# The attention stage: the value matmuls of an item before its row-maximum jobs

## The diff under test

In the loop over the items, the value matmuls of item i - 3 are issued right behind the scores of item i, ahead of the row-maximum jobs (in the last head: ahead of the projection). Nothing else differs; the programs of the other engines are the same.

```diff
         for h in range(H):
             for i in range(N2):
                 scores(h, i)
+                if i >= 3:
+                    values(h, i - 3)
+                elif h >= 1:
+                    values(h - 1, N2 - 3 + i)
                 if h + 1 < H:
                     for n in _jobs_at(i):
                         maxima(h + 1, n)
...
                     project(tt)
                     if tt >= 2:
                         transposes(tt - 2)
-                if i >= 3:
-                    values(h, i - 3)
-                elif h >= 1:
-                    values(h - 1, N2 - 3 + i)
```

## The computation

```python
qkv = x @ W_attn + b_attn                       # x is 4 x 4096 x 1024, 16 heads of 64
att = einsum('bqhd,bkhd->bhqk', q, k) * scale / temperature
att = att + slopes[h] * (pos_k - pos_q)         # causal: -inf above the diagonal
w = softmax(att, axis=-1)
y = einsum('bhqk,bkhd->bqhd', w, v)
x = layernorm(x + (y @ W_proj + b_proj))
h = silu(lin(x, w1)) * lin(x, w2)               # 1024 -> 4096
h = gelu(lin(h, h1)); h = gelu(lin(h, h2))      # 4096 -> 4096, twice
x = layernorm(x + lin(h, w3))                   # 4096 -> 1024
```

## Where the time went without the edit

| | before |
|---|---|
| time, median of 2 runs | 3770.64 us (3765.66 to 3775.62) |
| profiled execution, its own time | 3770.67 us |
| span of the profiled core (core 0), mean granted clock | 3768.8 us, 0.973 |
| spans of the other cores, their clocks | 3690.6 to 3720.4 us, 0.987 to 0.994 |
| PE, DVE, ACT, POOL busy | 3649.5, 1014.0, 1019.5, 258.2 us |
| granted clock of core 0, 900 to 1000 us; 800 to 900 us | 1.00; 0.74 |

### Its profile

The page is one execution under the profiler, slowest core; times in us unless marked ns, Lnnn a source line. Parts: engine busy times, 40 slices in busy tenths (PEclk is TensorE's granted clock), DMA queues, the critical chain, the costliest instruction groups (busy, mean ns, idle before and its releaser), DMA issues.

```text
span 3768.8 us, 48253 instructions; the slowest of 8 cores (3690.6 to 3768.8 us)
## 1 busy us (share of the span) xinstructions
PE 3649.5 (97%) x17055; PEld 1684.1 (45%) x17360; DVE 1014.0 (27%) x1509; ACT 1019.5 (27%) x1733; POOL 258.2 (7%) x342
## 2 busy tenths in 40 slices
PE   7998999999998899999999999999999999999998
PEld 3444444444444344444444444444444444444443
DVE  0067777757765652000000000052200000000005
ACT  2403777657767422111011011002110110110100
POOL 1001111101111210000000000000000000000000
PEclk9999999869979999999999999999999999999999
DMA  9413111001111444444444444444444444444452
GB/s 174 113 44 65 22 30 29 20 17 30 30 18 34 122 107 97 77 79 78 88 84 75 79 78 78 88 120 84 79 79 77 72 87 90 78 79 74 72 100 73
DMA packets 85698, 275.21 MB, mean 73 GB/s; under 512 B 26208, under 2 KB 46944, under 8 KB 61024
## 3 DMA queue, kind: packets, MB, share of 16 engines
q0 software_dynamic: 38560, 216.02, 32.0%
q1 hardware_dynamic: 46912, 56.09, 5.2%
HBM read 443.72 MB, written 29.49 MB: 126 GB/s over the span
## 4 chain that ended last, share of the span: by engine, by line
PE 91%; DMA 3%; issue 2%; DVE 2%; ACT 1%; POOL 0%; SPq 0%; DVEq 0%; ACTq 0%; POOLq 0%
PE ps L404 47%; PE ps L274 6%; PE ps L242 6%; PE ps L260 6%; PE ps L371 6%; PE ps L377 6%; PE ps L226 4%; PE ps L424 3%; PE ps L313 3%; PE ps L415 3%; PE ps L290 1%; DVE Mcols L475 1%; DMA rs<-yst 1%; ACT yst L597 1%; DMA Q_scr<-kst 1%
## 5 line engine op out<-in xcount | busy, mean ns | idle before, releaser
L404 PE MATMUL ps<-b_buf,wring 128*128 128x512 bf16 x4014 | 880.1, 379 | 4.3
L404 PE MATMUL ps<-a_buf,wring 128*128 128x512 bf16 x4014 | 880.1, 379 | 4.3
L620 ACT ACTIVATE PT<-ps 128x512 bf16<-128x512 f32 (+1 forms) x1152 | 630.0, 591 | 419.4 <-PE ps L274 254.8
L475 DVE TENSOR_REDUCE Mcols<-ps 128x1 f32<-128x1024 f32 (+3 forms) x640 | 669.9, 1085 | 187.8 <-PE ps L242 182.0
L404 PEld LDWEIGHTS ps<-a_buf,wring 128*128 128x128 bf16 x4096 | 400.8, 98 | 483.3
L404 PEld LDWEIGHTS ps<-b_buf,wring 128*128 128x128 bf16 x4096 | 400.8, 98 | 483.3
L560 DVE SCALAR_TENSOR_TENSOR silu_t<-ps,w3s_bc 128x512 f32<-128x512 f32 x32 | 20.5, 683 | 1876.3 <-PE ps L415 1874.4
L274 PE MATMUL ps<-Qh,Kh 72*128 72x512 bf16 (+3 forms) x1280 | 470.6, 378 | 15.4 <-ACT yst L597 5.3
L260 PE MATMUL ps<-PT,V_sb 128*65 128x512 bf16 (+6 forms) x1234 | 443.6, 377 | 27.5 <-ACT yst L597 26.4
L242 PE MATMUL ps<-Kh,Qh 72*128 72x512 bf16 (+3 forms) x1344 | 391.9, 368 | 11.6 <-DMA Qh<-qrows 5.6
L665 ACT ACTIVATE a_buf<-ps,scales 128x512 bf16<-128x512 f32 x128 | 87.9, 687 | 796.1 <-PE ps L404 796.1
(11 more groups left out here) (75 smaller groups left out, 1493.3 us busy)
## 6 DMA issues: line engine op xcount, KB each, us to landing
wring<-h1t POOLq DMA_DIRECT2D x64, 1024.0 KB, 8.1
wring<-h2t POOLq DMA_DIRECT2D x64, 1024.0 KB, 8.1
wring<-w12t POOLq DMA_DIRECT2D x32, 1024.0 KB, 8.2
b_buf<-w3t POOLq DMA_DIRECT2D x12, 1024.0 KB, 19.1
K_scr<-kst SPq DMA_DIRECT2D x8, 1024.0 KB, 10.8
Kh<-K_scr POOLq DMA_DIRECT2D x16, 512.0 KB, 5.2
rb<-vec_scr SPq DMA_DIRECT2D x64, 128.0 KB, 3.4
z<-x_own SPq DMA_DIRECT2D x16, 512.0 KB, 4.2
```

What stands on the lines that cost most here:

```text
L404: mm = e.matmul(bank(k % 8), wring[n % NRING][:, c, :], src, start=(c == 0), stop=(c == 31))
L475: e.reduce_max(Mcols[:, j, ch:ch + 1], psum[0:128, 512 * b0:512 * b0 + width], axis=AX.X).then_inc(S["p1mx"], 1)
L620: e.activation(PT[idx % NPT][:, 0:width], bank(idx % 3, n=width), ACT.Exp).then_inc(S["ex"], 1)
```

## On the chip

The edit cost 0.82% of the run time.

| | before | after |
|---|---|---|
| time, median | 3768.04 us (26 runs, 3719.93 to 4022.48) | 3812.64 us (27 runs, 3760.31 to 4337.69) |
| ratio to before | 1 | 1.0082, 95% interval 1.0044 to 1.0121 |
| profiled core, span, mean clock | core 0, 3768.8 us, 0.973 | core 3, 3759.7 us, 0.983 |
| core 1, span, mean clock | 3706.0 us, 0.993 | 3724.3 us, 0.993 |
| PE, DVE, ACT, POOL busy, profiled core | 3649.5, 1014.0, 1019.5, 258.2 us | 3631.8, 1008.7, 1017.3, 258.4 us |

The change makes the kernel slower by 0.8%, about 31 us (0.0082 x 3768). The medians hold executions in which a whole die ran at a lower clock, so the ratio, which leaves them out, is the number to use.

The account below looks back on a forecast made before the run. TensorE's order of work was taken to set the pace in the heads, VectorE close behind. A loss of 1.1 us per head, 16 us at most, was taken as 10, the last head returning about 1: 3780 us, between 3755 and 3810.

Parts of the forecast that it names:

- Each of the three waits grows by a job's time, 0.44 us, 1.3 us a head.: Bank 3 copy at items 3, 9 and 45: TensorE waits through the job's time too, about 0.44 us, then does it.
- At item 45 TensorE has slack towards VectorE, so part comes back, and 16 us become 10.: Item 45, dense stretch: TensorE's slack towards VectorE returns part of the loss, 16 us at most taken as 10.
- close behind: In the heads TensorE's order of work sets the pace, VectorE next: five maxima of 1024 columns without a gap in 5.79 us.
- At item 22 the copy starts perhaps 0.2 us earlier.: Item 23 has no row-maximum job, so at item 22 the copy can start perhaps 0.2 us earlier, a gain per head.
- Sum per head, 1.1 us.: Each head: 1.3 us lost less 0.2 us gained, 1.1 us, over 15 heads 16 us at most.
- The last head gives back about 1 us.: Last head: the earlier value matmuls give back about 1 us.
- About three waits a head, 0.5 us each.: Waits for bank 3 at group starts, 500 to 1500 us: 41 waits, together 21.4 us, about three per head.
- The strongest way to the other side: longer gaps might let core 0 keep its clock.: Rival in the heads: longer TensorE idle gaps let core 0 keep its clock, time about 3715 us; no separate chance given.

## Review

### Why the prediction fell short

The forecast was 3780 us, 10 us (0.3%) over the kernel before; measured was a ratio of 1.0082 (1.0044 to 1.0121), about 31 us. On the 3770.64 us that the forecast started from this gives about 3802 us, inside the stated 3755 to 3810 us, but near its upper end. The direction and the main mechanism were right, the size was a third. Two things were missing from the sum, a second wait three items after two of the places and a longer low clock in head 0. The main cause: at items 3, 9 and 45 of the 72 items of a head the first value matmul of a group waits for ScalarE's copy of bank 3, and the row-maximum job that used to run during that wait now comes after it. With the old order at these three items alone, an early head (from its first exponential to the next head's, at full clock) took 51.7 us, against 53.5 with the full change and 52.2 before; with the new order at these three alone it took 54.5. One job's TensorE time, about 0.44 us, is lost at each.

- *Each of the three waits grows by a job's time, 0.44 us, 1.3 us a head.* Right: items 3, 9 and 45 (counted from 0 in a head of 72 items) lost 0.44, 0.49 and 0.43 us. At item 9 the value matmul's idle time went from 0.29 to 0.93 us, with the copy of 0.58 us the same in both.
- *At item 45 TensorE has slack towards VectorE, so part comes back, and 16 us become 10.* This is the step that failed. It looked at TensorE's hidden wait ahead of a job and not at the engine that the job feeds. VectorE's reductions of 1024 columns take about 1.2 us each; before the change it worked through item 45 without a gap, and now it stood idle for 1.03 us ahead of that job's scores (at item 9 for 1.43 us, before 0.44). Nothing came back: three items later TensorE waited for the late reductions, 0.21 us at item 12 and the same at item 48, 0.43 us a head. With the reductions of the jobs at items 9 and 45 cut to half their columns, both losses went and a head took 53.0 us in place of 53.5. The prediction had seen VectorE "close behind" and drew the wrong sign from it.
- *At item 22 the copy starts perhaps 0.2 us earlier.* Right in mechanism and nearly in size there: item 22 gained 0.24 us, and the wait for the copy at item 23 went from 0.67 to 0.36 us. But items 16, 23, 27 and 52 gained 0.05 to 0.08 us each too: with the old order at items 3, 9 and 45 and the new everywhere else, a head took 0.5 us less than before the change. This term was too small by more than half.
- *Sum per head, 1.1 us.* Measured 1.3 (three places 1.8, the rest -0.5). The sum of heads 1 to 13 grew by 18.4 us, so the sum of 16 us for the heads before the discount was close, and the discount to 10 was the error. That it was close is in part luck: the missing 0.43 us and the missing gain of 0.3 us nearly cancel.
- *The last head gives back about 1 us.* From its first exponential to the end of the kernel, with the time lost at low clock taken off, the median core went from 2561.0 to 2560.0 us. This fits, but the cores of one profile lie up to 4 us apart, so it is not shown.
- *About three waits a head, 0.5 us each.* The count came from core 0, which ran at half clock in three stretches. A core at full clock has four a head, 28.8 us in 14 heads; the sum did not use the count.
- *The strongest way to the other side: longer gaps might let core 0 keep its clock.* The rival had the clock right as an actor and wrong in direction. With the new order in head 0 alone, head 0 took 70.8 to 96.3 us on the eight cores, mean 79.1; with the old order in head 0 and the new elsewhere, 61.2 to 69.6, mean 63.9; before the change the mean was 65.5, with the full change 82.7. So of 31 us some 20 are the later heads (18.4 us for heads 1 to 13 and 1.35 us for head 14), and the rest, about 11, fits the longer low clock in head 0, which took 17.2 us more in the mean of the eight cores of one profile each. The split is worked out and not shown. The kernel with the old order in head 0 alone has a ratio of 1.0053 to the kernel before (0.9972 to 1.0134), the one with the new order in head 0 alone 1.0081 (1.0015 to 1.0148): these intervals are too wide to split 1.0082, though the second says that head 0's order alone costs time.

By the Trainium skill, "TensorE: Matmul & The Clock Gate", section "What's actually happening", a busy TensorE is let back to 2.4 GHz. The trace has TensorE drawn busy for 69.49 of 70 us at a granted clock of 0.50, and the measurement decides: in head 0 being drawn busy was not enough. What in the new order keeps it down stays open. The longer waits at items 3, 9 and 45 alone don't account for it: with only these three places in the new order head 0 took 76.7 us in the mean, with everything but them 72.4, before the change 65.5 and with all of it 82.7. Idle gaps under the modelled ends can't be told apart there.

### What to carry to other kernels

When an engine waits for another at a fixed place in its program, look at what stands just ahead of that wait: here independent work put there was hidden by the wait, and the same work put behind it was paid in full, 0.43 to 0.49 us a place. Before counting on slack to absorb a delay, ask who is fed by the delayed work: an engine with little idle time of its own can hand the delay back some items later, as here with 0.21 us three items on. A reordering that gains at most places can lose at a few; intervals per item, averaged over heads, show both where totals show only their difference. Here the new order everywhere but at three items made an early head 0.5 us shorter than before.

### What was not expected of the hardware

The low clock after the start of head 0 took a few distinct lengths. On the sixteen cores of before and after it lasted 17 us (seven cores), 34 or 38 us (four), 65 us (one) and 92 us (four), at the same work; it was 17 us on six of eight cores before and on one of eight after. The order of matmuls within an item, without one matmul more or less, moved these odds.

Some later falls stand at a plain stall. In the kernel with the old order in head 0 alone the clock fell again on three cores at 408 to 413 us, for 51 to 55 us; these three, and none of the other five, had a wait of 1.6 to 2.5 us of TensorE for VectorE just there. Core 1 of that kernel, timeline:

```profile
408.83 0.18 DVE L498 RECIPROCAL rc<-rs 128x4 f32<-128x4 f32 x1 [3.76 <-DMA rs<-yst]
408.93 1.69 DVE L482 TENSOR_REDUCE Mcols<-ps 128x1 f32<-128x384 f32 x2
...
409.63 0.37 PE L242 MATMUL ps<-Kh,Qh 72*128 72x256 bf16 x1 [2.52 <-DVE Mcols L482]
```

VectorE stood 3.76 us before a small reciprocal whose input, a DMA, was late; the reductions behind it waited, and TensorE behind them. The clock fell at 408.4 us, 1.3 us into TensorE's wait of 2.52 us, and stayed at half until 463.0 us. That the stall is the cause is not shown, and length alone doesn't tell: core 0 of the kernel before fell at 719.0 us behind waits of 0.65 and 0.49 us, and core 2 of the same kernel had a wait of 2.1 us at 766 us for a DMA and kept its clock.
